# Encoder weights: one quarter kept on chip per group, weight sums and column sums on GpSimd

### Which function is being tuned?

```python
def enc(W1, b1, g, be, W2, b2):
    h = jax.nn.gelu(_ln(x @ W1.T + b1, g, be), approximate=False)   # x [1024, 2048], W1 [2048, 2048]
    return (h @ W2.T + b2).reshape(Bsz, N, D)                        # W2 [2048, 2048]
sr = enc(er_W1, er_b1, er_g1, er_be1, er_W2, er_b2)
si = enc(ei_W1, ei_b1, ei_g1, ei_be1, ei_W2, ei_b2)
...                                   # attention, superposition, measurement give z [1024, 512]
h = jnp.concatenate([z, r_x], axis=1)
h = jnp.maximum(h @ W_top1 + b_top1, 0.0)                            # the part r_x @ W_top1[512:] is the "top" group
```

### What was edited?

In a phase all products but the plain ones need the same weight quarter, (0, 0) in the phases of 5, 3, 6 and (1, 1) in those of 1, 4, 7, 2. That quarter is now loaded once per group and per half q into a tile of its own, `kept`, and the plain products (3 and 4) are split from it. The other products load one quarter each. Their sum with the kept one is made by POOL, no longer by DVE, and so are the column sums. POOL's list has the weight sum of t first, then input sums, squares (one sub-step earlier than before), then column sums. The high weights have 3 slots instead of 4, the layer norm ring 7 instead of 9.

```diff
 def encoders(nc, dram, w_stream, x_stream, enc_cols, moving_hi, moving_lo, base):
 
-    KT, BH, KS = IN // P, BATCH // 2, 4
+    KT, BH, KS, KH = IN // P, BATCH // 2, 4, 3
     ADD, SUB = ALU.add, ALU.subtract
-    W_OF = {1: ((0, 0), (1, 1), ADD), 2: ((1, 0), (1, 1), ADD), 3: ((0, 0),), 4: ((1, 1),),
-            5: ((0, 0), (0, 1), ADD), 6: ((1, 0), (0, 0), SUB), 7: ((0, 1), (1, 1), SUB)}
+    KEPT = {0: (0, 0), 1: (1, 1)}
+    W_OF = {1: ((0, 0), ADD), 2: ((1, 0), ADD), 3: (), 4: (), 5: ((0, 1), ADD), 6: ((1, 0), SUB), 7: ((0, 1), SUB)}
     X_OF = {1: ((0, 0), (1, 1), ADD), 2: ((0, 0),), 3: ((0, 1), (1, 1), SUB), 4: ((1, 0), (0, 0), SUB),
             5: ((1, 1),), 6: ((0, 0), (0, 1), ADD), 7: ((1, 0), (1, 1), ADD)}
     FIRST, SECOND = (5, 3, 6), (1, 4, 7, 2)
@@ -92,10 +92,13 @@
         return X_OF[OPS[o][2]] if o < PROJ else ((0, 0),)
 
     def w_loads(t):
-        return sum(len(w_parts(x)[:2]) for x in range(t % KS, t + 1, KS))
+        return sum(len(w_parts(x)) == 2 for x in range(t % KS, t + 1, KS))
 
     def w_sums(t):
-        return sum(len(w_parts(x)) == 3 for x in range(t))
+        return sum(len(w_parts(x)) == 2 for x in range(t))
+
+    def group_starts(t):
+        return t < SUBS and t % 2 == 0 and (t == 0 or STEPS[t // 2][4] != STEPS[t // 2 - 1][4])
 
     def op_loads(o, q):
         return sum(len(x_parts(x)[:2]) for x in range(o % 4, o + 1, 4))
@@ -136,7 +139,7 @@
     def sends(n, kind):
         return n if kind == 2 else n // 2
 
-    LN, LN_RING = 64, 9
+    LN, LN_RING = 64, 7
     LN_BASE = (90, 130)
 
     def ln_at(x):
@@ -181,8 +184,9 @@
         spare_hi, spare_lo = sb("spare_hi", [P, 16, BH], F32R), sb("spare_lo", [P, 16, BH], F32R)
         op_b = [at(f"op_b{u}", [P, 16, BH], (base, where["spare_hi"])[u]) for u in range(2)]
         op_a = [at(f"op_a{u}", [P, 16, BH], (base + 2 * SLOT, where["spare_lo"])[u]) for u in range(2)]
-        w_hi, w_lo = sb("enc_w_hi", [P, KS, 4, 256], F32R), sb("enc_w_lo", [P, KS, 4, 256], F32R)
-        w_b, w_a = at("enc_w_b", [P, KS, 4, 256], where["enc_w_hi"]), at("enc_w_a", [P, KS, 4, 256], where["enc_w_lo"])
+        w_hi, w_lo = sb("enc_w_hi", [P, KH, 4, 256], F32R), sb("enc_w_lo", [P, KS, 4, 256], F32R)
+        w_a = at("enc_w_a", [P, KS, 4, 256], where["enc_w_lo"])
+        kept = sb("enc_w_kept", [P, 2, 4, 256])
         stage = sb("enc_stage", [P, 10, BH])
         sum_i, sum_r = sb("colsum_i", [P, 2, BH]), sb("colsum_r", [P, 2, BH])
         hi_ring = at("enc_hi_ring", [P, 2, BH], where["colsum_r"])
@@ -193,6 +197,7 @@
         stat = ctx.enter_context(nc.psum_tensor("stat", [P, 4, 512], F32))
 
         w_landed = [sem(f"w_landed{i}") for i in range(KS)]
+        kept_landed = [sem("kept_landed0"), sem("kept_landed1")]
         op_landed = [sem(f"op_landed{i}") for i in range(8)]
         w_summed, w_hi_made, w_lo_made, w_used = sem("w_summed"), sem("w_hi_made"), sem("w_lo_made"), sem("w_used")
         op_summed, op_hi_made, op_lo_made = sem("op_summed"), sem("op_hi_made"), sem("op_lo_made")
@@ -251,12 +256,23 @@
         @block.sync
         def _(sp):
             def load_w(t):
-                if t >= KS:
-                    sp.wait_ge(w_used, t - KS + 1)
-                g = STEPS[t // 2][1]
-                for to, (r, k) in zip((w_a, w_b), w_parts(t)[:2]):
-                    sp.dma_start(to[:, t % KS, :, :], w_stream[((g * 2 + r) * 2 + k) * 2 + t % 2, :, :, :]
+                f, g, p, o, n = STEPS[t // 2]
+                if len(w_parts(t)) == 2:
+                    if t >= KS:
+                        sp.wait_ge(w_used, t - KS + 1)
+                    r, k = w_parts(t)[0]
+                    sp.dma_start(w_a[:, t % KS, :, :], w_stream[((g * 2 + r) * 2 + k) * 2 + t % 2, :, :, :]
                                  ).then_inc(w_landed[t % KS], 16)
+
+            def load_kept(n, q):
+
+                f, g = GROUP_AT[n]
+                if n:
+                    sp.wait_ge(w_summed, w_sums(2 * last_step(n - 1) + q) + 1)
+                    plain = [x for x, step in enumerate(STEPS) if step[4] == n - 1][1]
+                    sp.wait_ge(w_lo_made, 2 * plain + q + 1)
+                r, k = KEPT[f % 2]
+                sp.dma_start(kept[:, q, :, :], w_stream[((g * 2 + r) * 2 + k) * 2 + q, :, :, :]).then_inc(kept_landed[q], 16)
 
             def wait_rows(upto):
                 for x in range(upto - LN_RING + 1, upto + 1):
@@ -301,9 +317,13 @@
                         sp.wait_ge(sq_added, squares_before(y + 1) + (y % 16 == 0))
                 sp.dma_start(ring[:, x % LN_RING, :], dram["z"][e, c, half, :, :]).then_inc(ln_moved[x % LN_RING], 16)
 
-            load_op(0, 0), load_w(0), load_op(0, 1), load_w(1), load_op(1, 0), load_w(2)
+            load_op(0, 0), load_kept(0, 0), load_w(0), load_op(0, 1), load_kept(0, 1), load_w(1), load_op(1, 0), load_w(2)
             sp.dma_start(cols[:, :, :, :], enc_cols).then_inc(cols_landed, 16)
             for t in range(SUBS + 2):
+                if t and group_starts(t + 3):
+                    load_kept(STEPS[(t + 3) // 2][4], 0)
+                if t and group_starts(t + 2):
+                    load_kept(STEPS[(t + 2) // 2][4], 1)
                 if t + 3 < SUBS:
                     load_w(t + 3)
                 for o, q in loads(t):
@@ -332,13 +352,15 @@
                 nc.scalar.activation(op_slot(o, q, 1), op_slot(o, q, 0, raw=True), ACT.Copy).then_inc(op_hi_made, 1)
 
             def split_w(t):
-                if len(w_parts(t)) == 3:
+                if t >= KH:
+                    act.wait_ge(w_used, t - KH + 1)
+                if len(w_parts(t)) == 2:
                     act.wait_ge(w_summed, w_sums(t) + 1)
+                    source = w_a[:, t % KS, :, :]
                 else:
-                    act.wait_ge(w_landed[t % KS], 16 * w_loads(t))
-                    if t >= KS:
-                        act.wait_ge(w_used, t - KS + 1)
-                nc.scalar.activation(w_hi[:, t % KS, :, :], w_a[:, t % KS, :, :], ACT.Copy).then_inc(w_hi_made, 1)
+                    act.wait_ge(kept_landed[t % 2], 16 * (STEPS[t // 2][4] + 1))
+                    source = kept[:, t % 2, :, :]
+                nc.scalar.activation(w_hi[:, t % KH, :, :], source, ACT.Copy).then_inc(w_hi_made, 1)
 
             def acc_made(step, j):
                 if j:
@@ -481,19 +503,15 @@
                 nc.vector.tensor_tensor(op_slot(o, q, 0), op_slot(o, q, 0, raw=True), op_slot(o, q, 1).bitcast(F32),
                                         SUB).then_inc(op_lo_made, 1)
 
-            def sum_w(t):
-                parts = w_parts(t)
-                if len(parts) < 3:
-                    return
-                dve.wait_ge(w_landed[t % KS], 16 * w_loads(t))
-                if t >= KS:
-                    dve.wait_ge(w_used, t - KS + 1)
-                into = w_a[:, t % KS, :, :]
-                nc.vector.tensor_tensor(into, into, w_b[:, t % KS, :, :], parts[2]).then_inc(w_summed, 1)
-
             def split_w(t):
                 dve.wait_ge(w_hi_made, t + 1)
-                nc.vector.tensor_tensor(w_lo[:, t % KS, :, :], w_a[:, t % KS, :, :], w_hi[:, t % KS, :, :].bitcast(F32),
+                if len(w_parts(t)) == 2:
+                    source = w_a[:, t % KS, :, :]
+                else:
+                    if t >= KS:
+                        dve.wait_ge(w_used, t - KS + 1)
+                    source = kept[:, t % 2, :, :]
+                nc.vector.tensor_tensor(w_lo[:, t % KS, :, :], source, w_hi[:, t % KH, :, :].bitcast(F32),
                                         SUB).then_inc(w_lo_made, 1)
 
             def acc_made(step, j):
@@ -542,26 +560,6 @@
                         nc.vector.tensor_tensor(u.bitcast(F32R), u, hi_ring[:, y % 2, :], SUB).then_inc(f_lo, 1)
                         y += 1
 
-            started = set()
-
-            def add_columns(step):
-                f, g, p, o, n = STEPS[step]
-                if layer(g) != "l1":
-                    return
-                at, e = COLSUMS[step], encoder(g)
-                for kind, r, half in EARLY.get(p, ()) + LATE.get(p, ()):
-                    into = colsum(e, half)
-                    dve.wait_ge(drained, DRAINED[step + 1])
-                    if (e, half) not in started:
-                        started.add((e, half))
-                        nc.vector.tensor_tensor(into, unit(n, kind, 0), unit(n, kind, 1), ADD).then_inc(colsummed, 1)
-                        at += 1
-                    else:
-                        for j in range(2):
-                            dve.wait_ge(colsummed, at)
-                            nc.vector.tensor_tensor(into, into, unit(n, kind, j), ADD).then_inc(colsummed, 1)
-                            at += 1
-
             def centre(x):
                 e, rows, half, c = ln_of(x)
                 dve.wait_ge(stats_made, 4 * e + 2 - half)
@@ -574,12 +572,10 @@
                 dve.wait_ge(rstd_made, 2 * e + 2 - half)
```

(42 more changed lines are left out.)

### Where does the old version spend its time?

How to read it: one execution, slowest core, us unless ns; L and a number is a source line. 1 busy time by engine, 2 the same in 40 slices (tenths; PEclk the granted TensorE clock), 3 DMA queues, 4 the chain that set the end, 5 groups by cost and what they waited for, 6 DMA issues and landing times. The chain is left out here.

```text
span 2988.2 us, 31279 instructions
## 1 busy us (share of the span) xinstructions
PE 2664.0 (89%) x11488; PEld 2163.8 (72%) x11488; DVE 2107.3 (71%) x2001; ACT 985.0 (33%) x1248; POOL 1158.0 (39%) x509
## 2 busy tenths in 40 slices
PE   7999899998897988989699999779998699994596
PEld 5888788876775867778588888668886577773474
DVE  6445766798779977586558999895557278888425
ACT  3223322444344444333312222223222333332334
POOL 3010200420544012100047777666664568788100
PEclk9999999999999999999899999789999899997798
DMA  7676866899888998877633333446663633331300
GB/s 293 215 260 208 327 235 232 300 325 392 313 302 333 373 393 297 302 279 266 217 87 90 87 90 110 130 111 175 180 177 113 195 92 99 100 94 43 134 29 0
DMA packets 445036, 597.49 MB, mean 200 GB/s; under 512 B 32706, under 2 KB 303954, under 8 KB 435028
## 3 DMA queue, kind: packets, MB, share of 16 engines
q1 hardware_dynamic: 318532, 467.46, 45.8%
q10 hardware_dynamic: 125296, 127.96, 12.9%
q0 software_dynamic: 1056, 0.08, 0.1%
HBM read 470.58 MB, written 124.78 MB: 199 GB/s over the span
## 5 line engine op out<-in xcount | busy, mean ns | idle before, releaser
L341 ACT ACTIVATE enc_w_hi<-enc_w_a 128x1024 fp32r<-128x1024 f32 x238 | 252.2, 1060 | 610.8 <-DVE enc_w_a L492 464.5
L674 PE MATMUL acc<-moving_hi,enc_w_hi 128*128 128x512 f32 x960 | 384.0, 400 | 63.6 <-DVE enc_w_lo L496 57.0
L622 POOL TENSOR_TENSOR op_a<-op_a,op_b 128x1024 f32<-128x1024 f32 x60 | 170.6, 2864 | 669.8 <-DMA op_b<-enc_h 386.5
L937 PE MATMUL qkv_ps<-moving_hi,s_in 128*128 128x512 f32 x1280 | 400.7, 394 | 26.5 <-DMA s_in<-encoded 26.5
L1182 POOL TENSOR_TENSOR qkv_prod<-q,k 128x2048 f32<-128x2048 f32 x64 | 295.8, 4625 | 330.9 <-ACT k L844 240.1
L674 PE MATMUL acc<-spare_hi,enc_w_hi 128*128 128x512 f32 x944 | 374.3, 396 | 49.6 <-DVE enc_w_lo L496 49.6
L492 DVE TENSOR_TENSOR enc_w_a<-enc_w_a,enc_w_b 128x1024 f32<-128x1024 f32 x170 | 246.7, 1451 | 225.0 <-DMA enc_w_b<-in_w_stream 223.3
L674 PE MATMUL acc<-moving_lo,enc_w_hi 128*128 128x512 f32 x960 | 379.3, 395 | 0.0
L674 PE MATMUL acc<-moving_hi,enc_w_lo 128*128 128x512 f32 x960 | 378.6, 394 | 0.0
L496 DVE TENSOR_TENSOR enc_w_lo<-enc_w_a,enc_w_hi 128x1024 fp32r<-128x1024 f32 x238 | 307.8, 1293 | 92.5 <-ACT enc_w_hi L341 92.4
L674 PE MATMUL acc<-spare_lo,enc_w_hi 128*128 128x512 f32 x944 | 371.4, 393 | 0.0
(11 more groups left out here) (204 smaller groups left out, 4869.7 us busy)
## 6 DMA issues: line engine op xcount, KB each, us to landing
enc_w_a<-in_w_stream SPq DMA_DIRECT2D x238, 512.0 KB, 4.4
enc_w_b<-in_w_stream SPq DMA_DIRECT2D x170, 512.0 KB, 5.7
s_in<-encoded SPq DMA_DIRECT2D x512, 128.0 KB, 2.5
ln_ring<-enc_z SPq DMA_DIRECT2D x128, 256.0 KB, 7.5
attended<-attn_staged ACTq DMA_DIRECT2D x128, 256.0 KB, 2.9
a_in<-attended SPq DMA_DIRECT2D x256, 128.0 KB, 2.2
op_a<-enc_h SPq DMA_DIRECT2D x28, 1024.0 KB, 14.4
op_b<-enc_h SPq DMA_DIRECT2D x20, 1024.0 KB, 16.8
```

Of the source, the lines that this page charges most:

```text
L341: nc.scalar.activation(w_hi[:, t % KS, :, :], w_a[:, t % KS, :, :], ACT.Copy).then_inc(w_hi_made, 1)
L622: nc.gpsimd.tensor_tensor(a[:, 2 * u:2 * u + 2, :], a[:, 2 * u:2 * u + 2, :], b[:, 2 * u:2 * u + 2, :], parts[2]).then_inc(op_summed, 1)
L674: last = nc.tensor.matmul(bank(step, j), a[:, k, j * P:(j + 1) * P], b[:, k, :], start=q == 0 and k == 0 and i == 0, stop=q == 1 and k == ...
L937: last = nc.tensor.matmul(ps[:, g % BANKS, :], s_in[:, x % RING, c, a, :], weights[w][:, c, :], start=start and i == 0, stop=stop and i == ...
```

### What were the times without the change?

| | |
|---|---|
| median of 3 runs | 2988.93 us (2986.85 to 2995.03) |
| profiled execution | 2990.24 us, span 2988.2 us |
| PE busy | 2664.0 us (89%) |
| DVE busy | 2107.3 us (71%) |
| ACT busy | 985.0 us (33%) |
| POOL busy | 1158.0 us (39%) |
| mean granted PE clock | 0.948 of full |
| HBM read, written | 470.58 MB, 124.78 MB |
| loads of weight quarters, 512 KB each | 238 of enc_w_a and 170 of enc_w_b |
| column sums on DVE (L562, L557), 128x512 | 56 of 690 to 988 ns mean, 4 of 682 to 1231 ns |

### What did the forecast say?

PE sets the encoders' pace, losing time where low weights come late because DVE and DMA are both full. From 2989 us, 60 us given back and 25 us of new waits make 2954 us, range 2905 to 3010 us.

### Did it help?

The kernel now needs 1.4% more time.

The changed kernel takes 3030.87 us (median of 4 runs, 3029.15 to 3031.30) beside 2987.89 us for the kernel before on the same chip: ratio 1.0139, 95% interval 1.0122 to 1.0157. It is slower by 42 to 43 us (42 by the ratio, 43 by the medians). The span of its profiled execution is 3029.5 us. PE's last encoder matmul ends 1451.2 us into the span before and 1496.5 us after, 45.3 us later, so the whole loss arises in the encoders.

What follows compares the result with a forecast made beforehand.

Steps and rivals of the forecast that it cites:

- 60 us given back: Encoders: about 60 us regained of PE's 106.6 us of waits for late low weight parts and the lowered clock behind them.
- 25 us of new waits: Encoders: POOL's squares and sums in the first layer norm, and input sums meeting weight sums at phase changes, cost some 25 us.
- the change fits POOL on average: Encoders: with 491 us of weight sums and 109 us of column sums added, POOL reaches about 860 of 1,440 us.
- DVE's relief: Encoders: 252 us of weight sums and about 50 us of column sums leave DVE; an estimated 150 us lost to slowing under POOL.
- the removed loads help: Encoders: 170 of 408 weight loads, 89 MB, go, where DMA engines are 90 to 92% busy and PE waits for weights.
- overload of POOL's rate in the layer norm: First layer norm: POOL needs about 7 us per sub-step against PE's 5.4 us, for 16 sub-steps.
- the way to the other side: Phase changes, both layer norms: POOL's list becomes the chain, DVE slowed; 80 us new waits less 40 saved; slower chance 0.21.
- order: Theory from the experiments, POOL's list: weight sums take away POOL's lead over the other engines, so input sums come late.
- price: Theory from the experiments: a weight sum takes 2.4 us on POOL, 1.22 on DVE; each blocks the other while reading on-chip memory.

### Why was the prediction wrong?

The forecast was 2954 us, from 60 us given back and 25 us of new waits; the kernel took 3030.87 us. The main cause is that the weight sums were put into the same ordered list of POOL as the input sums of the phase changes: that move cost 66 us, and the rest of the change won 27 us back. Nearly all of the cost comes from the 39 of 170 weight sums that stand in, or just behind, a sub-step in which an input is formed (26 of them meet an input sum of POOL, 13 an input that is split without a sum). With these 39 moved back to DVE the changed kernel took 2969.95 us. With these 39 left on POOL and the other 131 moved back it took 3022.28 us, and with all moved back 2964.59 us. So 39 sums cost 58 us (3022.28 - 2964.59, 1.5 us each) and 131 cost 5 us (2969.95 - 2964.59, 0.04 us each). Each ratio to the kernel before is known to about 5 us either way, so the 58 us are clear of the noise and the 5 us hardly are.

At such a place a sub-step of PE takes 5.4 us, and POOL has a weight sum of 2.4 us and an input sum that takes 4.7 us undisturbed and 5.5 to 7.8 us beside DVE (up to 7.5 us in the kernel before, too). Before, POOL did the input sums alone and ahead of time: at the first such place after the start, sub-steps 36 to 38, they were done at 213.0 and 221.9 us, and ACT copied them at 224.0 and 227.6 us. After, POOL's first input sum waits for a weight sum, the next weight sum for that input sum, and ACT and DVE, which have the input ahead of the next weights in their lists, for both. ACT's wait for input sums rose from 20 to 142 us, and at that first place PE lost 7.4 us where it had lost 0.2 us.

Point by point:

- That the change fits POOL on average was right (566 us added, 600 forecast; POOL was busy 279 us of the first 1500 before, where the forecast had 259), as was DVE's relief (184 us less busy, about 150 forecast). The averages decided nothing.
- That the removed loads help was right in direction. With the kept quarter and its smaller rings, and both kinds of sums on DVE, the kernel took 2962.90 us beside 2991.53 us: 28.6 us. The prediction had put about 60 us, and counted DVE's relief in. No gain from the relief shows in any run: with the column sums on POOL or on DVE the times are 2964.59 and 2962.90 us, and the weight sums' move only cost.
- The step that failed is the term "new waits, some 25 us", for which the forecast gave no working: the weight sums' move cost 66 us (3030.87 - 2964.59, from two sessions whose times of the kernel before differ by 3.6 us). It had been seen that input sums meet weight sums at the phase changes, but it was sized together with an overload of POOL's rate in the layer norm, and the sum left out the lead that POOL lost and the weight sums that wait behind an input sum (the latter stood only in the way to the other side).
- The overload forecast for the first layer norm, 7 us of POOL work to a sub-step of 5.4 us, did not come to pass. PE lost 3.7 us in the 18 sub-steps around it after and 5.2 us before. A window over it, of the changed kernel (columns: us, busy and count of PE, PEld, DVE, ACT, POOL, then clock, DMA share, GB/s):

```profile
554.00:652.00 98.00, 97.05 (x423) 78.77 (x421) 59.77 (x76) 38.14 (x53) 83.28 (x47) 1.00 0.68 229
```

  In it POOL is busy 85% and PE is at 97 of 98 us and full clock. In these 18 sub-steps POOL did 30 squares in 47.9 us, 12 weight sums in 29.8 us and 5 column sums in 8.2 us. That is 2.7, 1.7 and 0.5 us to a sub-step, 4.8 us in all, where the forecast had 3.6, 2.2 and 1.3 us. The squares took 1.3 us undisturbed and 1.6 us on average; the forecast had used their mean of 1.82 us in the kernel before.
- The way in which the forecast said it would end on the other side, 3030 us by POOL's ordered list becoming the chain at every phase change, is what happened, except for the first layer norm's part in it; the second one's squares fall among input sums, and no run separates them. That its 3030 us was met is partly luck, since the sum differs: 66 us of new cost less 28.6 us, where it had 80 less 40.

In sum: 2991.5 - 28.6 (kept quarter) + 1.7 (column sums on POOL, within the noise) + 66.3 (weight sums on POOL) = 3030.9 us. These are steps from one measured kernel to the next, so they must add up.

How much of the 58 us of the colliding sums is order and how much price stays open. When the input sums were only held back until the weight sum of their sub-step was made by DVE, with no work added to POOL, the kernel took 2988.53 us: 24 us for the lost lead alone. At that first place it was the whole of the loss (8.0 us of PE's time, against 7.4 us with the weight sums on POOL), at the next one (sub-steps 54 to 60) a third (3.1 of 10.0 us more than with the weight sums on DVE and nothing held back). The other 34 us are left for the weight sums' own lateness behind the input sums, with POOL's longer time and the mutual blocking in it. That is argued from the order of the lists and not shown, since no run separates these. A kernel that gives POOL's input sums their lead back while the weight sums stay on it was not tried.

### What carries over to other kernels?

Before work is moved to an idle engine, look at what that engine's idle time is: here 670 us of waiting for landed inputs were its lead over the engines that need its results, and a short item with a tight deadline in the same ordered list spends that lead. Check the move at the sub-steps where two kinds of items meet, not by shares of the whole. Part of such a change can be had without the rest: the kept quarter, with both kinds of sums left on DVE, made this kernel 28.6 us faster.

### What did the runs show of the hardware?

DVE and POOL shut each other out more fully than was expected. In the kernel before, POOL's input sum in two halves ran from 217.17 to 221.92 us. A weight sum of DVE that takes 1.22 us alone began at 219.69 us and ended at 223.00 us, 1.1 us after POOL's end, so nearly all of its work was done after that end. In the changed kernel the low part of the weights took 3.36 us beside POOL for 1.22 us alone, and POOL's input sum 7.70 us for 4.75 us. DVE's 128x512 work with one of its two inputs in the memory of the accumulators (PSUM) took 0.67 to 0.69 us throughout (centring and scaling, means of 679 and 680 ns). A column sum of the same size with both inputs in the other on-chip memory (SBUF) took 0.68 to 2.90 us on DVE in the kernel before. The Trainium skill, "SBUF — State Buffer", section "SBUF: two separate sides", says that of a DVE instruction with both inputs in SBUF and a GpSimd instruction that reads SBUF, whichever starts first gets a shared pair of ports for the whole instruction and the other blocks; the trace agrees, with the 3.31 us for 1.22 us above. The Trainium skill's "GPSIMD Engine Reference", section "4.1 Engine selection", puts a GpSimd operation with two inputs at about twice VectorE's time; here it was 2.39 us for 1.22 us, which agrees.

Still, this price came to little away from the input sums: 131 weight sums moved from DVE to POOL cost 5 us in all.
